# The C projections as fp32 products, dt's chain and the first scores reordered, x in two transfers

**Trace summary.** The page is one execution under the profiler, slowest core; times in us unless marked ns, Lnnn a source line. Parts: engine busy times, 40 slices in busy tenths (PEclk is TensorE's granted clock), DMA queues, the critical chain, the costliest instruction groups (busy, mean ns, idle before and its releaser), DMA issues.

```text
span 495.1 us, 6970 instructions; the slowest of 8 cores (490.1 to 495.1 us)
## 1 busy us (share of the span) xinstructions
PE 475.5 (96%) x2439; PEld 369.2 (75%) x2439; DVE 345.3 (70%) x547; ACT 316.0 (64%) x550; POOL 280.3 (57%) x173
## 2 busy tenths in 40 slices
PE   6899799999999999999999999999999999997995
PEld 2587587888888888877888888788878888763553
DVE  1599769757585758575856687487747766878842
ACT  2778569886977695779576977597776743331110
POOL 1456766894769486848666769658755463200000
PEclk9999999999999999999999999999999999997998
DMA  7566795588388748955798599947862631559200
GB/s 198 165 177 218 223 285 178 181 255 280 107 280 265 240 116 255 285 200 169 234 294 264 192 270 320 315 167 226 264 206 73 190 107 44 182 156 293 91 0 21
DMA packets 35602, 98.87 MB, mean 200 GB/s; under 512 B 3696, under 2 KB 10480, under 8 KB 34416
## 3 DMA queue, kind: packets, MB, share of 16 engines
q1 hardware_dynamic: 35424, 98.29, 63.3%
q10 hardware_dynamic: 144, 0.13, 0.1%
HBM read 98.08 MB, written 0.33 MB: 199 GB/s over the span
## 4 chain that ended last, share of the span: by engine, by line
PE 74%; issue 11%; DVE 8%; ACT 3%; DMA 2%; POOL 2%; SPq 0%; POOLq 0%; DVEq 0%
PE bank L84 15%; PE bank L86 14%; PE bank L85 14%; PE bank L1066 10%; PE bank L1034 8%; PE bank L997 5%; PE bank L1038 5%; DMA w_raw<-in_w_tiles 2%; DVE conv L581 2%; PE bank L1053 1%; POOL attn L887 1%; DVE attn L781 1%; POOL w_lo L859 1%; PE bank L986 1%; DVE attn L606 1%
## 5 line engine op out<-in xcount | busy, mean ns | idle before, releaser
L859 POOL TENSOR_TENSOR w_lo<-w_raw,w_hi 128x1024 fp32r<-128x1024 f32 x71 | 175.1, 2467 | 75.0 <-ACT w_hi L419 75.0
L581 DVE SCALAR_TENSOR_TENSOR conv<-bank,par,conv 128x511 f32<-128x511 f32 (+2 forms) x192 | 143.1, 746 | 6.7 <-ACT conv L424 2.2
L84 PE MATMUL bank<-x_hi,w_hi 128*128 128x512 f32 (+1 forms) x312 | 125.2, 401 | 3.7 <-DVE conv L581 2.1
L86 PE MATMUL bank<-x_hi,w_lo 128*128 128x512 f32 (+1 forms) x312 | 119.8, 384 | 0.0
L85 PE MATMUL bank<-x_lo,w_hi 128*128 128x512 f32 (+1 forms) x312 | 119.5, 383 | 0.0
L621 DVE TENSOR_TENSOR x_tok<-bank,w_tab 128x512 f32<-128x512 f32 x64 | 44.0, 687 | 83.6 <-PE bank L997 83.4
L424 ACT ACTIVATE conv<-bank,par 128x512 f32<-128x512 f32 x64 | 49.5, 774 | 79.9 <-PE bank L86 79.9
L419 ACT ACTIVATE w_hi<-w_raw 128x1024 fp32r<-128x1024 f32 x71 | 74.3, 1047 | 3.4 <-DMA w_raw<-in_w_tiles 3.4
L1034 PEld LDWEIGHTS bank<-x_tok,attn 128*128 128x128 f32 x384 | 52.7, 191 | 27.2 <-issue 25.4
L84 PEld LDWEIGHTS bank<-x_hi,w_hi 128*128 128x128 f32 x312 | 59.1, 189 | 14.1 <-POOL w_lo L859 3.1
L86 PEld LDWEIGHTS bank<-x_hi,w_lo 128*128 128x128 f32 x312 | 58.8, 188 | 12.3
(11 more groups left out here) (133 smaller groups left out, 626.7 us busy)
## 6 DMA issues: line engine op xcount, KB each, us to landing
w_raw<-in_w_tiles SPq DMA_DIRECT2D x72, 512.0 KB, 5.1
f_raw<-in_w_ffn SPq DMA_DIRECT2D x48, 448.0 KB, 5.4
wo_raw<-in_w_out SPq DMA_DIRECT2D x58, 256.0 KB, 5.1
attn<-cum_rows SPq DMA_DIRECT2D x8, 1024.0 KB, 8.3
w_early<-in_w_ffn SPq DMA_DIRECT2D x4, 896.0 KB, 9.9
attn<-in_w_ffn SPq DMA_DIRECT2D x4, 896.0 KB, 16.3
w_middle<-in_w_ffn SPq DMA_DIRECT2D x2, 896.0 KB, 7.6
x_tok<-in_w_ffn SPq DMA_DIRECT2D x2, 896.0 KB, 9.6
```

The source lines that it names most:

```text
L84: nc.tensor.matmul(dst, st_hi, mv_hi, start=first, stop=False)
L86: return nc.tensor.matmul(dst, st_lo, mv_hi, start=False, stop=last)
L581: return nc.vector.scalar_tensor_tensor(out=acc, in0=src[:, lo - d:lo - d + n], scalar=scale, in1=acc, op0=ALU.mult, op1=ALU.add)
L859: nc.gpsimd.tensor_tensor(w_lo[t % SPLIT][:, :], w_raw[t % RAW], w_hi[t % SPLIT][:, :].bitcast(F32), ALU.subtract).then_inc(w_lo_done, 1)
```

**Old kernel.**

- three runs: 512.64 us median, 496.52 to 513.1
- the profiled execution's own time: 496.88 us
- its span, slowest core (the cores: 490.1 to 495.1): 495.1 us
- busy in the span: PE, DVE, ACT, POOL: 96%, 70%, 64%, 57%
- PE busy from 0 to 20, 20 to 45, 45 to 80 us: 15.36, 23.35, 31.03 us
- PE busy from 80 to 200, 200 to 400 us: 119.44, 200.00 us
- PE busy from 400 to 440, 440 to 495 us: 39.20, 47.11 us
- first w_lo (L859) starts; scan's end; first scores' subtraction (L887): 15.62; 25.18; 35.93 us

**Computes.**

```python
proj = jnp.einsum('bsd,ed->bse', x, in_proj_w)           # HID 512; gate 8192, hs 8192, B 8x128, C 8x128, dt 128
gate, hBC, dt = ...
hBC = silu(causal_conv1d(hBC, conv_w, taps=4) + conv_b)   # hs, Bm, Cm from it
dt = clip(softplus(dt + dt_bias), 0.0, 100.0); A = -exp(A_log)
A_cum = cumsum(dt * A, axis=-1)                           # per chunk of 128
L = exp(segsum(dt * A))
Y_diag = einsum('bzlhn,bzshn,bhzls,bzshp->bzlhp', Cc, Bc, L, hs * dt)
Y_off  = ...                                              # earlier chunks, through decayed states
y = Y_diag + Y_off + hs * D
out = groupwise_rmsnorm(y * silu(gate)) * norm_w @ out_proj_w.T
x = layernorm(x + out)
x = layernorm(x + ffn(x))      # weights base + mean|w - base| * sign(w - base)
```

**Modification.** Group C's half of a weight tile is no longer split: it comes by a transfer of its own into `wc` and is multiplied as fp32 with `x_c`, a copy of x's last 132 columns. So units of B and C split 512 columns instead of 1024. x arrives in two transfers. dt's chain has |z| straight from PSUM, z from VectorE, and unit 1's split after it. The clamp of the first scores goes from VectorE to GpSimd, in four pieces over two steps. In step 5 ScalarE's silus go before the exps, and VectorE weighs the first scores a step later. Near the end VectorE forms three units of weights ahead of the last sums and one behind them, instead of one and four.

```diff
@@ loads
-            sp.dma_start(w_raw[t % RAW], w_tiles[SEQ[t]]).then_inc(ld_w[t % RAW], 16)
+            sp.dma_start(w_raw[t % RAW][:, cols_of(t)], w_tiles[SEQ[t]][:, cols_of(t)]).then_inc(ld_w[t % RAW], 16)
+            if SEQ[t] < G:
+                load_wc(SEQ[t])
+        def load_wc(gi):
+            if gi >= RAW:
+                sp.wait_ge(pe_w, SLOT[gi - RAW] + 1)
+            sp.dma_start(wc[gi % RAW][:, :], w_tiles[gi][:, HID:TILE]).then_inc(ld_wc[gi % RAW], 16)
-        sp.dma_start(xs[:, :, :], xT).then_inc(ld_x, 16)
+        sp.dma_start(xs[:, 0, :], xT[:, 0, :]).then_inc(ld_x0, 16)
+        sp.dma_start(xs[:, 1:KD, :], xT[:, 1:KD, :]).then_inc(ld_x, 16)
@@ ScalarE: splits (cols_of(t) is 512 columns for a B/C unit, 1024 for a pair)
-            nc.scalar.activation(w_hi[t % SPLIT][:, :], w_raw[t % RAW], ACT.Copy).then_inc(w_hi_done, 1)
+            nc.scalar.activation(w_hi[t % SPLIT][:, at], w_raw[t % RAW][:, at], ACT.Copy).then_inc(w_hi_done, 1)
@@ ScalarE: dt's chain
-        split_hi(1)
-        nc.scalar.activation(z[:, :], ps_dt[:, :], ACT.Identity, bias=dtp[:, 0:1]).then_inc(z_done, 1)
-        act.wait_ge(z_done, 1)
-        nc.scalar.activation(ab, z[:, :], ACT.Abs).then_inc(ab_done, 1)
+        nc.scalar.activation(ab, ps_dt[:, :], ACT.Abs, bias=dtp[:, 0:1]).then_inc(ab_done, 1)
...
+        split_hi(1)
         act.wait_ge(lost_done, 1)
@@ VectorE
+        nc.vector.tensor_scalar(z[:, :], ps_dt[:, :], dtp[:, 0:1], None, ALU.add).then_inc(z_done, 1)
...
             if i == EXP_SLOTS[0]:
                 scale_rows()
-                weigh_scores(0)
             if i == EXP_SLOTS[0] + 1:
...
+                weigh_scores(0)
-            if i == EXP_SLOTS[0] - 1:
-                dve.wait_ge(diff0_done, HPG // 4)
-                nc.vector.tensor_scalar(scores_flat[0], scores_flat[0], 0.0, None, ALU.max).then_inc(clamp_done, 1)
...
-        form(range(at, at + 1))
+        form(range(at, at + 3))
         read_sums(PARTS - 1)
         gated(PARTS - 1)
-        form(range(at + 1, at + 5))
+        form(range(at + 3, at + 4))
...
-        form(range(at + 5, at + 8))
+        form(range(at + 4, at + 8))
@@ GpSimd
             nc.gpsimd.tensor_tensor(at, own, at, ALU.subtract).then_inc(diff0_done, 1)
+            pool.wait_ge(diff0_done, k + 1)
+            nc.gpsimd.tensor_scalar(at, at, 0.0, None, ALU.max).then_inc(clamp0_done, 1)
+        nc.gpsimd.tensor_copy(x_c[:, :, :], xs[:, :, OWN - HALO:S]).then_inc(x_c_done, 1)
-            if i == EXP_SLOTS[0] - 2:
-                for k in range(HPG // 4):
-                    first_diffs(k)
+            if i in (EXP_SLOTS[0] - 2, EXP_SLOTS[0] - 1):
+                for k in range(2):
+                    first_diffs(2 * (i - EXP_SLOTS[0] + 2) + k)
@@ TensorE: project_c
-            hi, lo = w_hi[t % SPLIT], w_lo[t % SPLIT]
+            pe.wait_ge(ld_wc[gi % RAW], 16 * (gi // RAW + 1))
             for k in range(KD):
-                last = mm3(nc, ps_c_of(gi)[:, 0:CW], blk(hi, 1, k), blk(lo, 1, k), x_hi[:, k, OWN - HALO:S],
-                           x_lo[:, k, OWN - HALO:S], k == 0, k == KD - 1)
+                last = nc.tensor.matmul(ps_c_of(gi)[:, 0:CW], wc[gi % RAW][:, k * P:(k + 1) * P], x_c[:, k, :], start=k == 0,
+                                        stop=k == KD - 1)
```

More of the change, by code:

```diff
@@ L124, in build_all @@
     w_raw = [w_raw3[:, i * TILE:(i + 1) * TILE] for i in range(RAW)]
+    wc = [sb(f"wc{i}", [P, HID]) for i in range(RAW)]
+    x_c = sb("x_c", [P, KD, CW])
     wo_raw = [sb(f"wo_raw{i}", [P, HID]) for i in range(WO)]
@@ L180, in build_all @@
     ld_last = [sem(f"ld_last{i}") for i in range(2 * RAW)]
+    ld_wc = [sem(f"ld_wc{i}") for i in range(RAW)]
     ld_f = [sem(f"ld_f{i}") for i in range(2)]
@@ L183, in build_all @@
     ld_unit = [sem(f"ld_unit{i}") for i in range(NU // BURST)]
-    ld_x, ld_wdt, ld_dtp, ld_par, ld_bcp, ld_d, ld_valid, ld_res, st_cum = sems(
-        "ld_x ld_wdt ld_dtp ld_par ld_bcp ld_d ld_valid ld_res st_cum")
-    x_hi_done, x_lo_done, const_set, const_done = sems("x_hi_done x_lo_done const_set const_done")
+    ld_x0, ld_x, ld_wdt, ld_dtp, ld_par, ld_bcp, ld_d, ld_valid, ld_res, st_cum = sems(
+        "ld_x0 ld_x ld_wdt ld_dtp ld_par ld_bcp ld_d ld_valid ld_res st_cum")
+    x_hi_done, x_lo_done, x_c_done, const_set, const_done = sems("x_hi_done x_lo_done x_c_done const_set const_done")
     dt_mm, z_done, ab_done, u_done, tanh_done, a_exp_done, w_done, lost_done, share_done, ln_done, l1p_done, sp_done = sems(
@@ L195, in build_all @@
     ctap3_done, ctap2_done, ctap1_done, cconv_done, c_done = sems("ctap3_done ctap2_done ctap1_done cconv_done c_done")
-    dots_done, x_tok_done, diff0_done, diff_done, clamp_done, exp_done, sc_done = sems(
-        "dots_done x_tok_done diff0_done diff_done clamp_done exp_done sc_done")
+    dots_done, x_tok_done, diff0_done, clamp0_done, diff_done, clamp_done, exp_done, sc_done = sems(
+        "dots_done x_tok_done diff0_done clamp0_done diff_done clamp_done exp_done sc_done")
     skip_done, diag_read, off_read, y_done, sg_done, g_done, sq_done = sems(
@@ L215, in norm_w, with cols_of @@
         return par[:, j, TAPS + 1:TAPS + 2]
+    def cols_of(t):
+        return slice(0, HID if SEQ[t] < G else TILE)
     def tap_params(t):
@@ L334, in load_w @@
             if t == RAW:
-                sp.wait_ge(pe_w, 1)
+                sp.wait_ge(pe_proj, 1)
             elif t > RAW:
                 sp.wait_ge(w_lo_done, t - RAW)
-            sp.dma_start(w_raw[t % RAW], w_tiles[SEQ[t]]).then_inc(ld_w[t % RAW], 16)
+            sp.dma_start(w_raw[t % RAW][:, cols_of(t)], w_tiles[SEQ[t]][:, cols_of(t)]).then_inc(ld_w[t % RAW], 16)
[5 more added lines that the diff above has]
+            sp.dma_start(wc[gi % RAW][:, :], w_tiles[gi][:, HID:TILE]).then_inc(ld_wc[gi % RAW], 16)
         def load_wo(j):
@@ L362, in _ @@
         sp.dma_start(wdt_raw[:, :], w_dt).then_inc(ld_wdt, 16)
-        sp.dma_start(xs[:, :, :], xT).then_inc(ld_x, 16)
+        sp.dma_start(xs[:, 0, :], xT[:, 0, :]).then_inc(ld_x0, 16)
+        sp.dma_start(xs[:, 1:KD, :], xT[:, 1:KD, :]).then_inc(ld_x, 16)
         load_w(0)
         load_w(1)
-        sp.dma_start(dtp[:, :], dt_par).then_inc(ld_dtp, 16)
         load_w(2)
@@ L377, in _ @@
                 sp.wait_ge(x_lo_done, KD)
-                sp.wait_ge(pe_w, 1)
+                sp.wait_ge(pe_proj, 1)
+                sp.wait_ge(x_c_done, 1)
                 load_cum(0)
@@ L418, in split_hi @@
                 act.wait_ge(pe_w, t - SPLIT + 1)
-            nc.scalar.activation(w_hi[t % SPLIT][:, :], w_raw[t % RAW], ACT.Copy).then_inc(w_hi_done, 1)
+            at = cols_of(t)
+            nc.scalar.activation(w_hi[t % SPLIT][:, at], w_raw[t % RAW][:, at], ACT.Copy).then_inc(w_hi_done, 1)
         def tap3(t):
@@ L445, in exp_scores @@
                 nc.scalar.activation(scores[gi % 2], scores[gi % 2], ACT.Relu).then_inc(clamp_done, 1)
-            act.wait_ge(clamp_done, gi + 1)
+                act.wait_ge(clamp_done, gi)
+            else:
+                act.wait_ge(clamp0_done, HPG // 4)
             nc.scalar.activation(scores[gi % 2], scores[gi % 2], ACT.Exp, scale=-1.0).then_inc(exp_done, 1)
@@ L478, in distance @@
             nc.scalar.activation(sgn[:, f, :], f_raw[f % 2][:, 0, :], ACT.Sign, saturate=False).then_inc(f_sign, 1)
-        act.wait_ge(ld_x, 16)
+        nc.scalar.dma_start(dtp[:, :], dt_par).then_inc(ld_dtp, 16)
         for k in range(KD):
+            act.wait_ge(ld_x if k else ld_x0, 16)
             nc.scalar.activation(x_hi[:, k, :], xs[:, k, :], ACT.Copy).then_inc(x_hi_done, 1)
-        split_hi(1)
         act.wait_ge(ld_dtp, 16)
+        nc.scalar.activation(a_exp, dtp[:, 1:2], ACT.Exp).then_inc(a_exp_done, 1)
+        act.wait_ge(a_exp_done, 1)
+        nc.scalar.activation(a_neg, a_exp, ACT.Copy, scale=-1.0).then_inc(a_exp_done, 1)
         act.wait_ge(dt_mm, 1)
-        nc.scalar.activation(z[:, :], ps_dt[:, :], ACT.Identity, bias=dtp[:, 0:1]).then_inc(z_done, 1)
-        act.wait_ge(z_done, 1)
-        nc.scalar.activation(ab, z[:, :], ACT.Abs).then_inc(ab_done, 1)
+        nc.scalar.activation(ab, ps_dt[:, :], ACT.Abs, bias=dtp[:, 0:1]).then_inc(ab_done, 1)
         act.wait_ge(ab_done, 1)
@@ L492, in _ @@
         nc.scalar.activation(tanh_t[:, :], ab, ACT.Tanh, scale=0.5).then_inc(tanh_done, 1)
-        nc.scalar.activation(a_exp, dtp[:, 1:2], ACT.Exp).then_inc(a_exp_done, 1)
-        act.wait_ge(a_exp_done, 1)
-        nc.scalar.activation(a_neg, a_exp, ACT.Copy, scale=-1.0).then_inc(a_exp_done, 1)
+        split_hi(1)
         act.wait_ge(lost_done, 1)
@@ L510, in _ @@
         for i in range(STEPS):
-            if i == slot(0) + 1:
-                act.wait_ge(ld_par, 16)
-            if 1 <= i <= UNITS:
+            if 1 <= i <= UNITS and i != EXP_SLOTS[0] + 1:
                 tap3(i - 1)
-            if i == EXP_SLOTS[0]:
+            gi = group_of(i, 1)
+            if gi is not None:
+                c_tap3(gi)
```

(41 more changed lines are left out.)

**Predicted.** TensorE was taken to bound the kernel from about 80 to 440 us, other engines' waits before, a serial chain through VectorE after. 1.3 + 1.0 + 3.7 + 1.2 = 7.2 us off 496.9 gave 490 us, range 486 to 494.5.

**Outcome.** About level: a run takes 0.49% more time than it did.

| | before | changed |
|---|---|---|
| median of 20 runs | 498.43 us | 500.7 us |
| lowest to highest | 496.07 to 568.78 | 496.05 to 526.23 |
| the profiled execution's own time, span | 496.88, 495.1 | 502.3, 500.6 |
| spans of its cores | 490.1 to 495.1 | 490.5 to 500.6 |
| ratio of times, 95% interval | | 1.0049 (1.0025 to 1.0073) |

A forecast was written before the change was run, and what follows sets the result against it.

The forecast's parts named there:

- C's product: Group C's matmuls as fp32: 0.43 us less per group, 1.3 us for three late groups, perhaps 1 us for four early.
- the start: TensorE's waits between 17 and 80 us: 3.7 of 4.5 us recovered through VectorE's lost clamp, halved splits, earlier dt chain.
- the end: Between gated product and mean square: three of four units of formed weights leave, counted as 1.2 us.
- its rival: GpSimd's clamp costs say 10 us with port conflicts, its splits hold TensorE, time ends near 500 us; slower: chance 0.03.

The follow-up runs named there:

- run 29: Not a label but a count: the kernel before, unchanged, was run 29 times on the two chips of the experiments; 501.3 us at its lowest, core mean 493.5 us.

**Why the prediction was wrong.**

The forecast was 490 us from 496.9, by four terms: 1.3 us for C's product in three late groups, 1.0 us for it in the four early ones, 3.7 us of waits at the start, 1.2 us at the end. The median was 500.7 us, 496 to 498 us where no core's clock was lowered in the feed-forward part. In short: by unit 20 the start lost 2.8 us instead of gaining 4.7, mainly because the clamp went to GpSimd; gains of some 3 us later cancel that; and a lowered clock near the end, in 9 of 20 runs, lifts the median from about 497.5 to 500.7 us. Core mean, below, is the mean span of the cores whose granted clock over the whole run was at least 0.985.

The failed step is the start. Of 4.5 us of TensorE's waits before 80 us, 3.7 were counted as recovered, because VectorE lost a clamp of 3.41 us and the splits and dt's chain got shorter. The waits did not shrink; they grew from 4.96 to 7.29 us (mean of the cores). Those for ScalarE went away (1.4 us), those for VectorE stayed (3.0 us, then 3.4), and those for GpSimd's splits went from 0.6 to 3.9 us. Unit 20 was evicted 2.8 us later than before. Two causes have runs behind them.

- The main one is the clamp of the first scores on GpSimd. It takes 4 x 1.49 us there instead of 3.41 us, in the same list as the subtractions and the splits of units 6 and 7, so from the first subtraction to the last clamp it is 12.7 us instead of 7.5 (core 3). With the clamp alone put back on VectorE (and the four subtractions in one step again) the core mean was 491.3 us instead of 493.0, and unit 20 came 1.5 us earlier; with only the scores' part put into the kernel before (the clamp, ScalarE's order, the later weighing) it was 495.5 us instead of 493.5, and unit 20 came 2.0 us later. The prediction had named this path as its rival, priced the clamp at 10 us with port conflicts, put its end near 500 us, and gave a slower outcome 0.03. The clamp took 6 us, not 10; for the splits its place in GpSimd's list counted. The halved splits of the first four units, counted as room for it, come before the scores land and leave no room after. That the median came near 500 us is luck: where no clock was lowered at the end, the changed kernel took 496 to 498 us.
- The second is the way of the first scores through memory. dt's scan ended 1.0 us earlier (median), but its store waited behind weight loads issued ahead of it: the broadcast left at 26.8 us instead of 26.1, and the first subtraction started at 34.2 us, as before (34.1). With one weight load issued behind the store instead of ahead of it the changed kernel had a core mean of 491.9 us instead of 493.0, and with the whole scores' part as before the same edit made 490.7 us of 492.1. That a lead on a chain reaches the end only through every link, here a store and a broadcast that nobody shortened, was not asked of the trace. By the Trainium skill, DMA: Bandwidth & Descriptors, section on queues, rings and completion order, each DMA engine takes the descriptors of one ring in their order; the store's 5.1 us after its issue, behind two weight loads, against 2.2 us agrees with it.

With both undone (the whole scores' part as before and the weight load behind the store) unit 20 came at 127.3 us in the mean of the cores, beside 127.1 before, and TensorE's waits were still 6.0 us. So even then nothing of the 4.7 us forecast for the start arrived: a TensorE that is done earlier waits longer for the same chains of the other engines. C's product, dt's chain and x's transfers were not run apart, so what each does at the start is not shown.

The granted clock adds to the loss. Between 40 and 80 us the mean loss by the clock's rows (1 minus clock, times the stretch) was 0.9 us a core before and 1.9 us changed, which is most of the 1.4 us by which unit 8 came later in the mean (59.6 to 61.0 us). It was 2.6 us in the kernel with the whole scores' part put back. A part of this is chance: the kernel before with only the end changed is the same up to here and lost 1.3 us.

The other terms. C's product was counted at 0.43 us a group and gave 0.39: the three late groups make 1.2 us against the 1.3 forecast. From unit 20 to unit 71 only 0.4 us of it shows, as the other units there took some 0.02 us longer each (eight of them in a row 47.7 us instead of 47.6); why, I did not find. The end was counted at 1.2 us and its path gave 1.26 us on every core; with the end alone changed the core mean fell by 1.6 to 2.0 us, and there the clock also held through the wait on four of eight cores, before on one. From unit 20 on these gains make 0.4 us, 1.3 us and, in the profiles, another 1.3 us for the clock at the end (42.0 us from aggregate to aggregate before, 40.7 us on the six changed cores without the 0.81). They and the start's loss, 2.8 us by unit 20, nearly cancel: 493.5 and 493.0 us.

The step from 497 to 501 us is neither: in 9 of the 20 changed runs pairs of cores had a lowered clock, in the profiled run 0.81 in the feed-forward part, which took 47.9 us instead of 40.4. The kernel before, run 29 times on two chips beside the variants of this section, had whole-run clocks as low on most of its cores and took 501.3 us at its lowest. Whether the change makes it more frequent is open.

Of the 2.8 us by unit 20 the last 1.3 come between units 10 and 12. VectorE's subtraction of the second group's scores took 2.28 us where GpSimd did not split at the same time, and up to 4.44 us where it did. Core 6, before, and then the changed kernel with what GpSimd did:

```profile
73.12 2.28 DVE L606 TENSOR_TENSOR attn<-cum_t,attn 128x2048 f32<-128x2048 f32 x1
```

```profile
75.58 4.02 DVE L626 TENSOR_TENSOR attn<-cum_t,attn 128x2048 f32<-128x2048 f32 x1
...
75.07 2.38 POOL L880 TENSOR_TENSOR w_lo<-w_raw,w_hi 128x1024 fp32r<-128x1024 f32 x1
```

On core 6 they overlap for 1.87 us and the subtraction is 1.74 us longer. Seven of eight cores had such an overlap in the changed profile (0.7 to 2.2 us longer) and two of eight before (0.4 and 0.7 us). The Trainium skill, SBUF — State Buffer, section on the two separate sides, calls the port pair that VectorE and GpSimd share an exclusive lock, held for a whole instruction; by that rule, the trace agrees. From unit 8 to unit 12 a core took 22.6 us without the overlap and up to 24.8 us with it. Whether the two meet goes with when the units land, and a part of that is chance: before and the kernel with only the end changed, the same up to there, had the overlap on two and on five of eight cores. The clamp's place goes with it too: in the three profiles with the clamp on GpSimd 18 of 24 cores had the overlap and the stretch took 23.6 us in the mean, in the five with it on VectorE 14 of 40 cores and 22.85 us. With the clamp alone put back, unit 20 came 1.9 us earlier in the mean of the cores, 1.3 us of it from this stretch; up to unit 8 the wait for the splits had fallen by 3.1 us and the waits for VectorE had grown by 2.6 us. So of the clamp's cost the longer wait for the splits, nearly made up by shorter waits for VectorE, is one part, and this overlap the other. In the kernel before with only the scores' part changed unit 20 came 2.4 us later in the mean, 1.5 us of it up to unit 8 and 0.8 us from this stretch. Conflicts of the kind that the prediction feared did come, but in a later subtraction of VectorE and not in the clamp.

**What to carry to other kernels.**

Before moving an instruction to another engine because the first is busy, read that engine's list around the new place: what stands behind it there, and who waits for that. Follow an earlier start through each link to TensorE, transfers included, and ask what is queued ahead of each of them. Where a wait grows, look at the clock's row behind it, as the clock can charge for the wait a second time. And when units move, look for instructions of VectorE and GpSimd that now meet: 1.3 us of the loss here were far behind the instruction that was moved.

**What the runs showed of the hardware.**

- A 128x512 clamp in SBUF takes GpSimd 1.49 us, more than the two-input subtraction of the same size (1.04 us) and more than a copy of 128x528 (0.62 us). VectorE took 3.41 us for four times the size.
- The granted clock has a lasting level of 0.81: it stood over the 25 us shown of dense matmuls, on one pair of cores of a die while the other pair stood at 1.00 (cores 2 and 3, cores 0 and 1). The 350 us of dense matmuls before it ran at 1.00. In the profile of the kernel before with the scores' part alone it was all four cores of one die and one pair of the other. The Trainium skill, TensorE: Matmul & The Clock Gate, Part 1, tells of a peak-current limiter at 13/16 of the clock, that is 0.8125, that takes a whole die; the value agrees, the whole die does not in the first of these profiles.
- Apart from that level the clock fell, in the stretches shown, behind a wait of TensorE (1.94 and 2.63 us on two cores); there its matmuls of 512 columns were 0.43 us apart, at 1.2 GHz, instead of 0.23 us at 2.4 GHz.
- A VectorE subtraction with both inputs in SBUF (128x2048) took 2.28 us alone and up to 4.44 us beside a GpSimd subtraction of 2.4 us; on core 6 the added 1.74 us are nearly the 1.87 us of overlap.
